# Another order of the work units of a graph, LSTM and expert kernel on four engines

### Which function is being tuned?

```python
h = relu(einsum('ts,bsh->bth', adj, x @ Wg0 + bg0))
h = relu(einsum('ts,bsh->bth', adj, h @ Wg1 + bg1))
for p in range(1, 5):
    wins = h[:, :nw * p, :].reshape(Bv * nw, p, Hd)
    last = _lstm_last(Wih[p-1], Whh[p-1], bih[p-1], bhh[p-1], wins)
    h = h.at[:, arange(nw) * p + (p - 1), :].set(last)
...
idx = argmax(xf @ router_w.T + router_b, axis=-1)
h = relu(einsum('nd,ndh->nh', xf, W1[idx]) + b1[idx])
out = relu(einsum('nh,nhd->nd', h, W2[idx]) + b2[idx])
...
x = x + gnn(layernorm(x), ...)
x = x + ffn(layernorm(x), ...)
```

### What does the change do?

Only the table of orders is another one. Each engine has the same units as before, with the same instructions and waits.

```diff
--- before.py
+++ after.py
@@ -159,24 +159,22 @@
 
 ORDER = {
     "PE":
-        "warm y0 rs y1 w0 w1 v0 v1 y3 z0 y2 w3 z1 v3 a0 z3 a1 a3 w2 v2 X10 X30 z2 X00 a2 X20 X40 X50 Et0 X41 H41 X51 "
-        "Ex0 H51 El0 Ew01 Ew00 X60 Eo0 X61 Et1 Eb00 H61 Eb01 X62 Ex1 Eb02 Eb03 El1 H62 Eq00 Eo1 Eq01 Eb10 Eb11 X63 "
-        "Eq02 X64 Et2 Eq03 H64 Eb12 Ex2 X65 El2 H65 Eb13 Eq10 Eo2 X66 H66 Eq11 Eb20 Eq12 Eq13 Eb21 Et3 Eb22 Eq20 Eb23 "
-        "Ex3 Eq21 El3 Ew30 Ew31 Eq22 Eo3 Eq23 Eb30 Eb31 Eb32 Eb33 Eq30 Eq31 Eq32 Eq33",
+        "warm y0 rs w0 y1 y2 y3 w1 v0 v1 w2 w3 z1 z0 v2 v3 a1 z2 z3 a0 X10 a3 a2 X30 X00 X20 X40 Et0 X50 X41 H41 X51 Ex0 "
+        "H51 El0 Ew00 Ew01 X60 Eo0 X61 Eb00 Et1 Eb01 H61 Eq00 Ex1 X62 El1 Eb02 H62 Eo1 Eq01 Eb03 Eb10 Eq02 X63 Et2 Eb11 "
+        "X64 H64 Eq03 Ex2 X65 Eb12 H65 El2 Eq10 X66 H66 Eb13 Eo2 Eq11 Eq12 Eb20 Et3 Eq13 Eb21 Eb22 Ex3 Eq20 Eq21 El3 Eb23 "
+        "Ew30 Eq22 Eo3 Ew31 Eb30 Eb31 Eb32 Eq23 Eb33 Eq30 Eq31 Eq32 Eq33",
     "ACT":
-        "table loads bg0 sums y0 y1 lw0 lw1 w0 w1 lw2 lw3 y3 lw4 lw5 w3 y2 a0 lw6 a1 a3 w2 ew0 G10 G30 T10 G00 a2 T00 "
-        "T30 ew1 G20 T20 G40 T40 G50 eb T50 G41 Ex0 T41 G51 T51 G60 T60 Eo0 Em00 G61 Em01 T61 Ex1 Em02 ew2 ew3 Em03 "
-        "G62 Eo1 T62 Em10 Em11 G63 T63 G64 Ex2 T64 Em12 G65 Em13 T65 Eo2 G66 T66 Em20 Em21 Em22 Ex3 Em23 Eo3 Em30 "
-        "Em31 Em32 Em33",
+        "table loads y0 sums lw0 bg0 y1 y2 lw1 y3 lw2 w1 w0 lw3 lw4 w2 w3 a1 lw5 lw6 a0 G10 a3 T10 a2 G30 G00 T30 T00 G20 "
+        "T20 ew0 G40 T40 G50 eb T50 G41 Ex0 T41 G51 ew1 T51 G60 Eo0 T60 ew2 Em00 G61 Ex1 ew3 Em01 T61 Em02 G62 Eo1 T62 "
+        "Em03 Em10 G63 T63 G64 T64 Em11 Em12 Ex2 G65 T65 G66 Eo2 T66 Em13 Em20 Em21 Em22 Ex3 Eo3 Em23 Em30 Em31 Em32 Em33",
     "DVE":
-        "ls0 ln0 ls1 ls2 ln1 ls3 gb ln2 sums ln3 z0 lw1 lw3 z1 lw2 lw5 z3 lw0 a1 lw4 a3 eb0 lw6 eb1 a0 C10 z2 eb2 C30 "
-        "K10 C00 L10 a2 K00 L00 K30 C20 L30 eb3 K20 L20 eb4 C40 Es0 K40 C50 L40 En0 K50 C41 L50 Ex0 K41 Ep0 C51 Eg0 "
-        "L41 K51 L51 Ec0 Er0 Eh0 C60 b1 K60 Es1 L60 Em00 En1 C61 Em01 Ex1 K61 L61 Em02 Ep1 Eg1 Ec1 Em03 Er1 Eh1 C62 "
-        "K62 L62 C63 Em10 K63 Es2 L63 Em11 En2 C64 Ex2 K64 Ep2 L64 Eg2 Ec2 Er2 Ef0 Eh2 C65 K65 L65 Em12 Em13 C66 K66 "
-        "L66 Em20 Ef1 Es3 Em21 En3 Em22 Ex3 Em23 Ep3 Eg3 Ec3 Er3 Eh3 Ef2 Em30 Em31 Em32 Em33 Ef3",
+        "ls0 ln0 ls1 ls2 ls3 ln1 ln2 sums ln3 gb lw2 z1 z0 lw1 lw3 lw0 z3 a1 lw5 z2 lw4 C10 a0 a3 K10 lw6 L10 C30 eb0 eb1 "
+        "a2 eb2 C00 K30 K00 C20 L00 eb3 K20 L30 L20 C40 Es0 K40 eb4 L40 C50 En0 K50 L50 C41 b1 Ex0 K41 C51 Ep0 L41 Eg0 "
+        "K51 L51 Ec0 Er0 Eh0 C60 K60 Es1 L60 Em00 En1 C61 Ex1 Em01 K61 Ep1 L61 Eg1 Ec1 Er1 Eh1 Em02 C62 K62 L62 Em03 Es2 "
+        "C63 K63 L63 Em10 En2 C64 Ef0 K64 L64 Ex2 Em11 C65 Ep2 K65 Eg2 L65 Ec2 Er2 Em12 Eh2 C66 K66 L66 Em13 Es3 Em20 Ef1 "
+        "En3 Em21 Ex3 Em22 Ep3 Eg3 Ec3 Er3 Eh3 Em23 Em30 Ef2 Em31 Em32 Em33 Ef3",
     "Pool":
-        "const mask lp0 lp1 gbias lp2 lp3 ew0 e11 e13 e10 e12 e20 ev0 p0 ev1 e30 e23 e21 e22 e31 p1 ew1 ew2 ew3 e4 p2 "
-        "p3",
+        "const mask lp0 lp1 lp2 gbias lp3 e11 e13 e10 e12 ev0 ev1 p0 ew0 e20 e30 e23 e21 e22 e31 ew2 p1 ew1 ew3 e4 p2 p3",
 }
 
 
```

### What does the profiler show before the change?

The page is one execution under the profiler, slowest core; times in us unless marked ns, Lnnn a source line. Parts: engine busy times, 40 slices in busy tenths (PEclk is TensorE's granted clock), DMA queues, the critical chain, the costliest instruction groups (busy, mean ns, idle before and its releaser), DMA issues.

```text
span 94.5 us, 1794 instructions; the slowest of 8 cores (93.0 to 94.5 us)
## 1 busy us (share of the span) xinstructions
PE 82.5 (87%) x587; PEld 72.4 (77%) x587; DVE 70.4 (75%) x192; ACT 51.4 (54%) x122; POOL 25.9 (27%) x59
## 2 busy tenths in 40 slices
PE   4976859999793999769999949999999999899980
PEld 1354447799583999658989939999999999799970
DVE  0358706989999799895898997498897778792930
ACT  5003456869986886617387655716564635304600
POOL 6926500007115960930450920503000003000000
DMA  1598999800000000000000000000001001000101
GB/s 46 114 291 191 283 316 333 331 26 7 3 3 0 0 3 0 0 0 0 7 0 0 0 0 0 0 7 3 0 13 42 7 0 55 0 0 0 62 0 55
DMA packets 2857, 5.20 MB, mean 55 GB/s; under 512 B 448, under 2 KB 1952, under 8 KB 2720
## 3 DMA queue, kind: packets, MB, share of 16 engines
q1 hardware_dynamic: 2704, 5.02, 17.4%
q10 hardware_dynamic: 144, 0.07, 0.2%
HBM read 4.56 MB, written 0.52 MB: 54 GB/s over the span
## 4 chain that ended last, share of the span: by engine, by line
PE 56%; DVE 16%; DMA 8%; issue 6%; ACT 5%; SPq 4%; POOL 1%; ACTq 0%; DVEq 0%
PE bank L526 10%; PE bank L527 9%; PE bank L528 9%; DMA gact<-in_lstm_w 8%; PE bank L544 4%; PE bank L735 3%; PE bank L658 3%; PE bank L663 3%; PE bank L659 2%; PE bank L573 2%; PE bank L637 2%; SPq L375 2%; ACT gact L841 2%; DVE cand L1036 2%; PE bank L669 2%
## 5 line engine op out<-in xcount | busy, mean ns | idle before, releaser
L841 ACT ACTIVATE gact<-bank,gbias 128x256 f32<-128x256 f32 (+1 forms) x52 | 21.3, 492 | 11.5 <-PE bank L663 8.6
L867 ACT ACTIVATE hm_hi<-bank 128x512 fp32r<-128x512 f32 x16 | 9.5, 599 | 4.6 <-PE bank L528 3.0
L898 DVE SCALAR_TENSOR_TENSOR hm_lo<-bank,hm_hi 128x512 fp32r<-128x512 f32 x16 | 10.7, 683 | 0.7 <-ACT hm_hi L867 0.7
L526 PE MATMUL bank<-xn2T_hi,ew_hi 128*128 128x256 f32 x32 | 11.2, 349 | 0.0
L446 POOL TENSOR_TENSOR x2T<-h_of_p,xT 128x64 f32<-128x64 f32 (+6 forms) x18 | 6.9, 410 | 13.8 <-DVE h_of_p L1004 13.8
L526 PE MATMUL bank<-hm_hi,ew_hi 128*128 128x256 f32 x32 | 9.6, 300 | 0.0
L527 PE MATMUL bank<-xn2T_hi,ew_lo 128*128 128x256 f32 x32 | 9.0, 281 | 0.0
L527 PE MATMUL bank<-hm_hi,ew_lo 128*128 128x256 f32 x32 | 9.0, 280 | 0.0
L528 PE MATMUL bank<-xn2T_lo,ew_hi 128*128 128x256 f32 x32 | 9.0, 280 | 0.0
L528 PE MATMUL bank<-hm_lo,ew_hi 128*128 128x256 f32 x32 | 8.9, 280 | 0.0
L853 ACT ACTIVATE tc<-cell 128x256 f32<-128x256 f32 (+1 forms) x15 | 6.4, 433 | 4.5 <-DVE cell L990 2.8
(11 more groups left out here) (139 smaller groups left out, 241.0 us busy)
## 6 DMA issues: line engine op xcount, KB each, us to landing
gact<-in_lstm_w SPq DMA_DIRECT2D x3, 512.0 KB, 8.8
ew_raw<-in_expert_w SPq DMA_DIRECT2D x1, 1040.0 KB, 12.9
x_nat<-in_x_nat SPq DMA_DIRECT2D x4, 128.0 KB, 4.6
xT<-in_xT SPq DMA_DIRECT2D x1, 512.0 KB, 11.3
out_x<-x_nat SPq DMA_DIRECT2D x4, 128.0 KB, 1.9
adj_raw<-in_adjT SPq DMA_DIRECT2D x1, 256.0 KB, 4.5
gact<-in_lstm_w SPq DMA_DIRECT2D x1, 256.0 KB, 6.1
gw_raw<-in_gnn_w SPq DMA_DIRECT2D x1, 128.0 KB, 4.4
```

What stands on the lines that cost most here:

```text
L526: nc.tensor.matmul(o, w_hi, r_hi, start=start, stop=False)
L841: nc.scalar.activation(gact[:, BUFFER[k], q, 0:N], gate_ps(k, i, q), ACT.Tanh if q == G_ else ACT.Sigmoid, bias=gbias[:, b:b + 1]).then_in ...
L867: nc.scalar.activation(hm_hi[i % NHM][:, :], mid_bank(k, j)[:, :], ACT.Relu).then_inc(hm_hi_ready, 1)
L898: return nc.vector.scalar_tensor_tensor(out=dst, in0=src, scalar=0.0, in1=hi.bitcast(F32), op0=ALU.max, op1=ALU.subtract)
```

### How long did it take before?

| | before |
|---|---|
| median of 3 runs | 96.3 us (95.93 to 96.85) |
| the profiled execution's own time | 96.38 us |
| its span on the slowest core, which is profiled | 94.5 us (93.0 to 94.5 over the cores) |
| granted TensorE clock | 1.0 (0.998 on one core) |

### Did it help?

Slower: a run takes 1.0% more time than it did.

| | before | new order |
|---|---|---|
| median of 20 runs | 96.56 us (95.81 to 98.18) | 97.78 us (96.73 to 99.92) |
| the profiled execution's own time | 96.38 us | 98.7 us |
| its span on the slowest core | 94.5 us (93.0 to 94.5) | 96.9 us (93.9 to 96.9) |
| granted TensorE clock, by core | 0.998 to 1.0 | 0.957 to 0.982 |

The ratio is 1.0105, 95% interval 1.0071 to 1.014: the new order is about 1% slower. Unless "all runs" is said, ratios, counts of cores and their spans in this text leave out executions in which one half of the chip was slow as a whole or which took over 1.5% longer than the fastest of their kernel, as the profiled one of the new order did; a median in microseconds is that of all runs.

The account below looks back on a forecast made before the run. It took TensorE as the bound: no idle time worth the name from 57 us, about 4.1 us of waits between 25 and 57 us. Gains of 0.5, 0 and 0.8 us, together 1.3 off 96.3, gave 95.0 us, range 93.7 to 96.8.

Parts of the forecast that it names:

- All instructions stay, so only the waits can shrink: TensorE between 25 and 57 us: only its three waits, about 4.1 us together, can shrink; from 57 us no order helps.
- the 1.3 us forecast: Whole kernel: 0.5 us ahead of X50, 0 at X60 and 0.8 us at Eo1, off 96.3 us.
- K20 (the new LSTM state of batch 2, for which X50 waits) 1.2 us earlier: VectorE's full string: expert weights (about 0.8 us) and a low part (about 0.4 us) leave it; K20 about 1.2 us earlier.
- the low part of batch 3: VectorE's string ahead of K20: about 0.4 us of work placed behind K20 instead.
- The way to the other side: Expert weights on GpSimd slow the way to X60, Et0 holds X50, first z late: 97.3 us; slower by over 1% 0.20.
- 0.7 us back at Et0: TensorE ahead of X50: Et0 must wait for GpSimd's sums behind K20, taking about 0.7 us of the gain back.
- the 0.5 us forecast for the part ahead of X60: At X50: K20 about 1.2 us earlier, less about 0.7 us at Et0, counted as 0.5 us gained.
- VectorE beside GpSimd: VectorE instructions beside GpSimd's expert weights ran long: first cell product 1.25 us, pick's two 1.53 us; moving them apart helps.
- X60 waits on a chain that stays as it is: TensorE's 1.4 us wait at X60: a chain of latencies the change leaves as it was, gain 0.
- 0.8 us of the 1.2 us at Eo1: TensorE's wait for the second block's one-hot: expert weight pieces start earlier, pick runs unbroken, 0.8 of 1.2 us back.
- Its three terms: Case of 97.3 us: about 0.8 us from expert weights on GpSimd, 1.2 us from Et0, 0.5 us from first z.

### Why was the prediction wrong?

**The main cause of the 1%.** In the new order TensorE waits four times within 6 us just ahead of and around the first two-token LSTM steps, and its granted clock falls to 0.50, that is 1.2 instead of 2.4 GHz, for 6.8 us on five of the eight profiled cores and for 3.4 us on three. In one execution of the changed kernel the three cores with the long low clock took 74.24 to 74.33 us from their first LSTM product to TensorE's end, and the four whose clock stayed up 73.13 to 73.18 us, with the stretches ahead of the fall and at the end alike. Over its counted runs the clock was low on 29 of 40 cores, and on 2 of 80 of the kernel before measured beside it; in the 20 runs of the first measurement no run had fewer than 3 such cores. The time is that of the slowest core of eight, so nearly every run pays the 1.1 us. With products of zeros put into these waits, which bring no unit forward, the clock stayed up on all 48 counted cores and the time was 0.9967 (0.9915 to 1.0019) of the kernel before instead of 1.0079. The prediction had no term for the clock: it took the 1.0 of the page of before as given, although the change was all about where TensorE waits.

The Trainium skill, page "TensorE: Matmul & The Clock Gate", section "What's actually happening", says that "the default state is throttled, and activity releases the throttle", with two levels, and that the chip's watch on the activity is not aligned to the kernel. The two levels agree with the 0.50 and 1.00 of these traces, and the second point would fit that one kernel in one execution had cores of both kinds; no run here shows that alignment itself.

**All instructions stay, so only the waits can shrink.** This is the step that failed. The instructions stay, but TensorE's busy time grew from 82.5 to 85.1 us, because the same products ran at half the clock for some microseconds. The gain was mis-sized too: of the 1.3 us forecast, 0.6 us are there on cores at full clock, 0.1 us ahead of X60 (the first product of the three-token stream) and 0.5 us behind it, and the kernel with the products of zeros, where the clock is up, cannot be told from the kernel before in the time.

**K20 (the new LSTM state of batch 2, for which X50 waits) 1.2 us earlier.** It came 0.8 us earlier (27.6 for 28.4 us, medians over the cores). The first cell product on VectorE did shrink, from 1.25 to 0.43 us, and the low part of batch 3 did move behind K20, as forecast. What the sum left out is idle time within VectorE's full string of work: up to K20 it is 13.8 instead of 14.7 us long, with 1.1 instead of 0.8 us of idle time. Two gaps are in it on all eight cores. The first, 0.4 us, is a wait for TensorE ahead of the first z (a step of the graph layers), which began 1.0 us later than before (14.8 for 13.8 us): ScalarE now copies the first products of two more batches and splits one more LSTM weight before it gives out the first relu of the graph layers (at 13.2 instead of 11.8 us on one core). The way to the other side had put this delay at 0.5 us; most of it was covered, as VectorE had a low part of an LSTM weight to do meanwhile. The second gap, 0.5 us, lies between a cast and its successor (the first two steps on the expert biases), which now stand side by side.

**0.7 us back at Et0 (the transposes of the first expert block, now ahead of X50).** The direction was right, the size was not: TensorE waited 0.4 us there on cores whose clock was at half well ahead of it and 0.9 to 1.0 us on the others. X50 started 0.3 us earlier than before on cores at full clock (28.8 for 29.1 us, medians) and 0.6 us later in the first profiled execution, where the clock fell on every core; 0.5 us earlier was forecast. Of the 0.5 us forecast for the part ahead of X60, 0.1 us was there on cores at full clock (X60 at 40.05 for 40.13 us). With only this pair swapped in the old order the wait was 2.2 us, the clock fell on 14 of 24 cores and the time rose by 2.3%; with the pair swapped back in the new order the time was 0.9983 (0.9945 to 1.0021) of the kernel before, and the low clock lasted 3.4 us and not mostly 6.8.

**VectorE beside GpSimd.** Right as a mechanism: the first cell product and the two instructions of the pick became short when the expert weight pieces on GpSimd moved away from them. It was not gone, though: on a full-clock core of the new order the cell product of the first two-token step took 1.34 us instead of 0.41 beside GpSimd's copy of the even tokens, which had come forward. It began 0.6 us earlier than on the same core before and ended 0.3 us later (29.87 for 29.55 us), so this lead is lost. The piece of the expert weights moved to 32.4 us, which the way to the other side feared, slowed nothing more than before: the instructions of VectorE beside it took 0.72 and 0.64 us, at the same places before 0.73 and 0.70 us. The Trainium skill, page "SBUF — State Buffer", section "SBUF: two separate sides", says that a VectorE operation with two SBUF inputs and a GpSimd operation that reads SBUF exclude each other by a lock; the 0.43 and 1.25 us of the first cell product agree.

**X60 waits on a chain that stays as it is.** The wait itself is nearly as it was: 1.4 us before, 1.2 to 1.4 us after. But at full clock the stretch from H41 (the state products of the first two-token stream) to X60 grew from 8.1 to 8.7 us. TensorE now waits 0.7 us within it for the low part that the router of the first block needs, and did not before; on VectorE the copy b1 (0.4 us) now stands just ahead of that part.

**0.8 us of the 1.2 us at Eo1 (the transpose of the second block's one-hot).** The wait went altogether, and the idle time of TensorE from X60 to the end fell from 1.7 to 0.5 us; but its busy time there grew from 49.1 to 49.8 us with the same 389 products recorded, at full clock, so that the stretch gained 0.5 us. No run shows what makes the products longer there. With the old order up to X60 and the new one behind it, this stretch was 50.34 us long as well.

**The way to the other side**, 97.3 us, named an early wait, Et0 and the expert weights on GpSimd, and came near the measured 97.8 us by luck: at full clock all of them together leave the kernel level with the one before. Its three terms (0.8, 1.2 and 0.5 us on top of 95.0) would add up to 97.5 us.

### What carries over to other kernels?

When a change moves waits of TensorE, ask of every stretch how much it will idle there within a few microseconds, and put a price on the clock beside the price of the wait: here the order with its four waits of 0.4 to 1.1 us was about level with the old one at full clock, and the clock cost 1.1 us. Where the slowest of several cores is timed, a fall on some cores counts as a fall on all. A few products of zeros into a free bank, where the engine would wait anyway, test such a theory quickly.

Starting the front of a pipeline earlier brings nothing where the engine behind it is full: X10 came 1.4 us sooner and X40 did not.

### What did the runs show of the hardware?

- With one wait of 2.2 us at about 29 us, in a stretch in which TensorE had been busy, 14 of 24 cores had the half clock for a time; with one of 1.4 us at this point 8 of 200, and with four waits of 1.1, 0.6, 0.4 and 0.4 to 1.0 us and work between them 75 of 104. The counts go by the mean clock of a core and don't tell where it fell. On the profiled cores it fell at or behind these waits on 4 of 8, on 0 of 16, and on 12 of 16.
- The low clock lasted 3.4 us on the 4 cores of the profiled execution with X50 ahead of Et0; in the first profiled execution of the new order it lasted 6.8 us on 5 cores and 3.4 us on 3. On all five the wait for Et0 fell into it, but on one of the three as well, so what decides between the two stays open.
- At half clock the products with 256 columns started 0.21 us apart, at full clock 0.12 us. From X10 to the end, a low clock of 6.8 us cost a core of the new order 1.1 to 1.6 us, and one of 3.4 us from nothing to 0.8 us; in the old order with Et0 ahead one of 3.4 us cost 1.3 us.
- A cast to bf16 on VectorE and an instruction that needs its result left 0.5 us between them when side by side, on the 7 cores looked at; where another unit stood between them nothing was seen of it.
- A wait of 1.9 to 4.7 us for the normalised input ahead of y1, on 8 of the 40 profiled cores with the new order at the front, was followed by the half clock between 10 and 19 us on 5 of them, two of these in the kernel with zeros. The longest such wait in each of the five executions was 2.0 to 4.7 us, and 1.5 to 1.7 us in the three with the old order at the front. One core of the old order with Et0 ahead had the half clock there behind a wait of 1.9 us for another input. No run took this apart, and what it adds to the difference between the two orders stays open.
